# A fused attention and ternary feed-forward layer on eight cores: the weight-sum loads gated by later progress, and one add moved between engines

**Trace summary.** The page is one execution under the profiler, slowest core; times in us unless marked ns, Lnnn a source line. Parts: engine busy times, 40 slices in busy tenths (PEclk is TensorE's granted clock), DMA queues, the critical chain, the costliest instruction groups (busy, mean ns, idle before and its releaser), DMA issues.

```text
span 1421.9 us, 18654 instructions; the slowest of 8 cores (1397.5 to 1421.9 us)
## 1 busy us (share of the span) xinstructions
PE 1089.8 (77%) x6529; PEld 726.0 (51%) x6529; DVE 572.9 (40%) x826; ACT 573.4 (40%) x752; POOL 429.0 (30%) x240
## 2 busy tenths in 40 slices
PE   1766777686647767889355789999999977699996
PEld 0223677676637753334133556777777733244442
DVE  0003000303000012583766556786767887432234
ACT  0000331022413225520357675777863455654421
POOL 4887878888831000000411111001100002700000
PEclk9999889999957888999777789999999998789998
DMA  9999999999959997896059777888863265864214
GB/s 292 332 336 329 330 333 298 277 311 262 298 191 313 325 304 255 266 303 228 1 192 297 264 280 237 287 279 272 281 207 117 75 237 197 304 210 148 89 60 178
DMA packets 62192, 348.20 MB, mean 245 GB/s; under 512 B 7453, under 2 KB 7837, under 8 KB 26141
## 3 DMA queue, kind: packets, MB, share of 16 engines
q1 hardware_dynamic: 40965, 203.86, 44.0%
q0 software_dynamic: 21136, 143.14, 30.6%
HBM read 329.67 MB, written 17.83 MB: 244 GB/s over the span
## 4 chain that ended last, share of the span: by engine, by line
PE 35%; DMA 26%; POOL 12%; ACT 9%; DVE 9%; issue 8%; DVEq 0%; ACTq 0%; POOLq 0%; SPq 0%
DMA mem<-x_full 14%; PE pb L880 13%; POOL mem L510 12%; PE pb L819 8%; DMA mem<-wv 5%; PE pb L836 4%; PE pb L717 4%; ACT mem L1476 3%; DMA mem<-wdn 3%; PE pb L729 2%; PE pb L696 2%; DMA mem<-wup 2%; DVE mem L1078 2%; DMA mem<-wo 2%; DMA mem<-xo_t 1%
## 5 line engine op out<-in xcount | busy, mean ns | idle before, releaser
L510 POOL TENSOR_TENSOR mem<-mem 128x2048 f32<-128x2048 f32 x63 | 284.1, 4510 | 48.4 <-DMA mem<-x_full 47.5
L819 PE MATMUL pb<-mem 128*128 128x256 bf16 x2048 | 244.1, 279 | 15.6 <-ACT mem L1476 13.2
L880 PE MATMUL pb<-mem 128*128 128x512 fp8e4 x1024 | 230.3, 387 | 27.3 <-ACT mem L1476 26.7
L819 PEld LDWEIGHTS pb<-mem 128*128 128x128 fp8e4 x2048 | 202.9, 100 | 57.0 <-issue 22.2
L880 PEld LDWEIGHTS pb<-mem 128*128 128x128 bf16 x1024 | 100.8, 99 | 155.6 <-issue 41.1
L1476 ACT ACTIVATE mem<-mem 128x2048 fp8e4<-128x2048 f32 x64 | 126.0, 1993 | 62.8 <-DVE mem L1078 62.8
L1456 ACT ACTIVATE mem<-mem 128x2048 f32<-128x2048 f32 x60 | 114.3, 1906 | 86.5 <-DMA mem<-wup 66.1
L836 PE MATMUL pb<-mem 128*128 128x512 bf16 x512 | 125.3, 389 | 11.3 <-DVE mem L1240 11.3
L565 PE MATMUL pb<-mem 128*104 128x512 f32 x128 | 67.0, 674 | 62.7 <-DMA mem<-wq 62.7
L1078 DVE TENSOR_SCALAR mem<-mem 128x2048 f32<-128x2048 f32 x64 | 85.1, 1348 | 27.1 <-DMA mem<-wdn 21.6
L696 PE MATMUL pb<-mem 128*128 128x104 f32 x512 | 72.7, 312 | 27.0 <-DMA mem<-wv 25.8
(11 more groups left out here) (149 smaller groups left out, 1249.3 us busy)
## 6 DMA issues: line engine op xcount, KB each, us to landing
mem<-x_full POOLq DMA_DIRECT2D x64, 1024.0 KB, 12.9
mem<-wup POOLq DMA_DIRECT2D x32, 1024.0 KB, 13.0
mem<-wdn POOLq DMA_DIRECT2D x32, 1024.0 KB, 7.5
mem<-wdn SPq DMA_DIRECT2D x32, 1024.0 KB, 6.7
mem<-wup SPq DMA_DIRECT2D x28, 1024.0 KB, 9.2
mem<-wup_park SPq DMA_DIRECT2D x96, 256.0 KB, 5.5
mem<-wq SPq DMA_DIRECT2D x16, 1024.0 KB, 14.9
mem<-wk_t SPq DMA_DIRECT2D x16, 1024.0 KB, 14.8
```

Of the source, the lines that this page charges most:

```text
L510: g_x.up(gp.tensor_tensor(acc[:, :], acc[:, :], xsl[i][:, :], AX.add), ("x", j))
L819: mm = te.matmul(pb[b][:, i * 256:(i + 1) * 256], ups[up_slot(n)][:, cc * 128:(cc + 1) * 128], xq[:, cc * T + q * 256:cc * T + (q + 1) * 256],
L880: mm = te.matmul(pb[t][:, :], hq[t][:, fc * 128:(fc + 1) * 128], w8d[i % 16][:, j * 512:(j + 1) * 512], start=(fc == 0), stop=(fc == NFCH ...
```

**Starting point.**

| | us |
|---|---|
| Time, median of 3 runs | 1416.88 |
| Lowest and highest run | 1416.07 and 1477.9 |
| The profiled execution's own time | 1423.47 |
| Its span, the slowest core (core 0) | 1421.9 |
| Spans of the eight cores | 1397.5 to 1421.9 |
| Busy in the span: TensorE, VectorE, ScalarE, GpSimd | 1089.8, 572.9, 573.4, 429.0 |
| Mean DMA rate over the span, one core | 245 GB/s |

**Reference program.**

```python
def fwht(x): ...                       # normalized Walsh-Hadamard transform, last axis
def act_quant(x, bits):                # one scale per token
    scale = 127 / clip(max(abs(x), axis=-1), EPS)
    return clip(round(x * scale), -127, 127) / scale
def weight_quant(w):                   # one scale for the whole matrix
    scale = clip(mean(abs(w)), EPS)
    return clip(round(w / scale), -1, 1) * scale
def hbitlinear(x, w): return act_quant(fwht(x)) @ weight_quant(w).T

# scores are multiplied by a mask: row i has entries i..i+9 if i % 10 == 0, else none,
# so a row without entries has the plain mean of all values as its context
a = softmax(q @ k.T / sqrt(128) * mask) @ v @ wo + bo
x = layernorm(x + a)                                  # x: 8192 x 2048
h = square(relu(hbitlinear(x, w_up)))                 # w_up: 4096 x 2048
y = layernorm(x + hbitlinear(h, w_down))              # w_down: 2048 x 4096
```

**Modification.**

- The sum loads begin with the last one in the list (its buffer is the accumulator of the input rows), and so all wait for the matmul `cs` that reads it. Loads 0 to 2 follow freely; loads 3 to 10 wait also for steps of the Hadamard transform, loads 11 to 16 for the output-weight chunks 53, 55, ... 63; the rest again for buffers alone.
- ScalarE's sums are moved in its program to fit: three before the context bias, the rest up to the spreads of the first tiles. The total, the scale and the first four roundings and signs come after the quantization of tiles 0 and 1.
- VectorE adds the mean row to all eight tiles; GpSimd adds none.
- The buffers of quantized tiles 0 and 1 move, and SyncE loads up chunk 4 into the place set free before the store of the band, no longer after the second tile's transposes. Chunks 4 to 14 use five buffers in turn, not six from chunk 9 on.
- `late(m)` handles one tile in each of pairs 0 to 4, and quantization and transposes come one pair later.

```diff
@@ -36,7 +36,7 @@
 WSLOT = [1, 2, 0, 3]
-UPSLOT = WSLOT + [5, 1, 2, 0, 3, 4]
+UPSLOT = (WSLOT + [5]) * 2 + WSLOT + [4]
@@ -255,7 +255,7 @@
         hm = at(R3, D)
-        q16 = [at(o, D, F16) for o in (196608, 200704)] + \
+        q16 = [at(o, D, F16) for o in (122880, 126976)] + \
             [at(t % 2 * 4096, D, F16) for t in range(2, NT)]
@@ -319,7 +319,7 @@
         def slot_up(j):
-            return UPSLOT[j] if j < 10 else UPSLOT[4 + (j - 10) % 6]
+            return UPSLOT[j] if j < 15 else UPSLOT[9 + (j - 15) % 6]
@@ -410,22 +410,20 @@
                 weights(i)
+            def up_load(j):
+                if j == 4:
+                    sp.wait_ge(v_z.sem, v_z["ol", 15])
+                elif j == 14:
+                    sp.wait_ge(v_z.sem, v_z["add", NT - 1])
+                else:
+                    sp.wait_ge(a_w.sem, a_w["sgn", 0, j - 5 if j < 14 else j - 6])
+                d_wq[slot_up(j)].dma(sp.dma_start(
+                    out=wst[slot_up(j)][:, :], in_=wup_d[j]), j)
+
+            up_load(4)
             sp.wait_ge(v_at.sem, v_at["band"])
             d_bp.dma(sp.dma_start(out=band_park, in_=band[:, :]), "all")
-
-
-            def up_load(j):
-                if j == 4:
-                    sp.wait_ge(p_z.sem, p_z["xq", 1, 1])
-                elif j == 9:
-                    sp.wait_ge(v_z.sem, v_z["add", 3])
-                    sp.wait_ge(g_z.sem, g_z["add", NT - 1])
-                else:
-                    sp.wait_ge(a_w.sem, a_w["sgn", 0, j - 5 if j < 9 else j - 6])
-                d_wq[slot_up(j)].dma(sp.dma_start(
-                    out=wst[slot_up(j)][:, :], in_=wup_d[j]), j)
-
-            for j in range(4, 32):
+            for j in range(5, 32):
                 up_load(j)
@@ -513,23 +511,22 @@
             gp.wait_ge(g_x.sem, g_x["x", NX - 1])
-            for s in range(32):
+            for s in [31] + list(range(31)):
                 i = s % 3 if s < 28 else WSLOT[s - 28]
...
                     gp.wait_ge(a_w.sem, a_w["abs", 0, s - 3])
-                if s == 10:
+                if 3 <= s < 11:
+                    gp.wait_ge(p_z.sem, p_z["hx", (s - 3) // 2,
+                                            (s - 3) % 2 * 4])
+                elif 11 <= s < 17:
+                    gp.wait_ge(p_at.sem, p_at["w", 53 + 2 * (s - 11)])
+                if s == 0:
                     gp.wait_ge(p_at.sem, p_at["ET", 3])
...
                                          in_=wup_d[SUMS[s]]), s)
-            for t in range(4, NT):
-                if t == 4:
-                    gp.wait_ge(v_z.sem, v_z["out", NT - 1])
-                    gp.wait_ge(a_z.sem, a_z["hm", 3])
-                g_z.up(gp.tensor_tensor(hx[t][:, :], hx[t][:, :], hm[:, :],
-                                        AX.add), ("add", t))
             for j in range(32):
@@ -770,7 +767,6 @@
-            wsum(0, 4)
             te.wait_ge(v_z.sem, v_z["hb"])
@@ -797,6 +793,7 @@
             flip_x(1)
+            wsum(0, 4)
@@ -860,8 +857,8 @@
                     had2(*block_at(m))
-                if 5 <= m < 11:
-                    flip_x(m - 3)
+                if 6 <= m < 12:
+                    flip_x(m - 4)
                 if m in flip_at:
@@ -1119,12 +1116,14 @@
                 outer(t)
-            for s in range(28, 32):
+            def kept(s):
                 i = WSLOT[s - 28]
...
                                         apply_absolute_value=True))
+
+            kept(31)
             ve.wait_ge(d_bo.sem, d_bo["all"])
@@ -1137,7 +1136,6 @@
                     AX.subtract), ("bl", k))
-            wsum(0)
             for g in (1, 3):
@@ -1154,8 +1152,6 @@
             v.up(ve.memset(fb[:, 0:1], 0.0), "hb")
-            wscl(0, pb[4])
-
             def shift(t):
@@ -1165,10 +1161,7 @@
             def peak(t):
-                if t < 4:
-                    ve.wait_ge(v_z.sem, v_z.seen["add", t])
-                else:
-                    ve.wait_ge(g_z.sem, g_z["add", t])
+                ve.wait_ge(v_z.sem, v_z.seen["add", t])
                 v_z.up(ve.tensor_reduce(zmax[:, t:t + 1], hx[t][:, :], AXL.X,
@@ -1200,28 +1193,29 @@
             def late(m):
-                if m < 2:
-                    shift(m + 2)
-                    peak(m + 2)
-                elif m < 4:
-                    peak(2 * m)
-                    peak(2 * m + 1)
-                elif m == 4:
+                if m < 5:
+                    shift(m + 3)
+                    peak(m + 3)
+                elif m == 5:
                     scales(2, NT)
-                if 4 <= m < 10:
-                    quant(m - 2)
+                if 5 <= m < 11:
+                    quant(m - 3)
             shift(0)
-            wround(0, 0)
-            wround(0, 1)
+            peak(0)
             shift(1)
-            peak(0)
             peak(1)
...
             quant(1)
-            wround(0, 2)
-            wround(0, 3)
+            shift(2)
+            peak(2)
+            for s in range(28, 31):
+                kept(s)
+            wsum(0)
+            wscl(0, pb[4])
+            for j in range(4):
+                wround(0, j)
@@ -1478,7 +1472,7 @@
             se.wait_ge(v_at.sem, v_at["consts"])
-            for s in range(14):
+            for s in range(3):
                 wabsum(0, s)
@@ -1505,35 +1499,37 @@
                 own_high(cc)
-                if cc % 2:
-                    wabsum(0, 14 + cc // 2)
             keep_x(0)
...
                 own_high(cc)
-            for s in range(18, 22):
-                wabsum(0, s)
+            wabsum(0, 3)
+            wabsum(0, 4)
             for cc in range(12, 16):
                 own_high(cc)
+            wabsum(0, 5)
+            wabsum(0, 6)
             keep_x(2)
-            for s in range(22, 28):
+            for s in range(7, 16):
                 wabsum(0, s)
-
             for k in range(4):
...
                      ("bh", k))
+            wabsum(0, 16)
             for g in (0, 2):
...
                                    pb[4 + g][:, :], ACT.Copy), ("bf", g))
+                wabsum(0, 17 + g // 2)
+            wabsum(0, 19)
+            wabsum(0, 20)
             for ns in range(4):
...
             def spread(t):
-                sg = v_z if t < 4 else g_z
-                se.wait_ge(sg.sem, sg["add", t])
+                se.wait_ge(v_z.sem, v_z["add", t])
                 if t == 2:
@@ -1558,25 +1554,26 @@
             def late(m):
-                if m < 2:
-                    spread(m + 2)
-                elif m < 4:
-                    spread(2 * m)
-                    spread(2 * m + 1)
-                elif m == 4:
+                if m < 5:
+                    spread(m + 3)
+                elif m == 5:
                     root(2, NT)
-                if 5 <= m < 11:
-                    ints(m - 3)
+                if 6 <= m < 12:
+                    ints(m - 4)
             spread(0)
+            wabsum(0, 21)
+            wabsum(0, 22)
             spread(1)
-            wsign(0, 0)
-            wsign(0, 1)
+            wabsum(0, 23)
             root(0, 2)
+            spread(2)
+            for s in range(24, 28):
+                wabsum(0, s)
             ints(0)
             ints(1)
-            wsign(0, 2)
-            wsign(0, 3)
+            for j in range(4):
+                wsign(0, j)
```

**After the run.** Run time went down by 1.1%.

The changed kernel took 1403.61 us (median of four executions), against 1417.24 us before: a ratio of 0.989, 95% interval 0.986 to 0.992. Measured again beside a later experiment it was 1398.7 us against 1419.1 us: 0.985, interval 0.983 to 0.987. So it is faster, by 1.1 to 1.5%, and not by the 2.8% that was forecast. The profiled executions took 1423.47 us before and 1403.73 us after. Executions in which one die ran visibly slower than the other are left out of all ratios.

What follows compares the result with a forecast made beforehand. From the value weights to the end of the output weights, transfers, not TensorE, were taken as the bound. Terms of -30 - 10 - 3 + 3 = -40 us gave 1377 us, range 1358 to 1402 us.

Steps and rivals of the forecast that it cites:

- 3 us lost at the end of the attention part: From the output weights to the pairs: added tail less what the pairs return, net about 0 to 3 us lost.
- The gain by the value weights: Sixteen value chunks, freed of sum loads, go nearer TensorE's pace: 38 us, counted as 30 for a clock of 0.81.
- The gain up to the end of the output weights: Own-token chunks lose competing sum loads, about 10 us; rest of the Hadamard transform and output weights, 3 us.
- The tail: After the output weights: some fourteen sum loads at 3.4 us, 48 us; first pair about 10 us later against band's end.
- three adds more ahead of the first pair and four in the pairs: VectorE's extra adds, on its early path and in the pairs, were claimed to fit beside ScalarE.
- What the pairs should return: Up pairs: chunk 4 already there shrinks the 16.41 us wait for up chunks to a few, returning most delay.
- The strongest way to the other side: After output weights: sums at 6.2 us each, ScalarE's evictions queue behind, costing 50 us and more; 0.08 for slower.

**Why the prediction was wrong.**

The forecast was 1377 us, 40 us less than before, as the sum of 30 us in the value weights, 13 us in the Hadamard transform and the output weights, and 3 us lost at the end of the attention part. The measured time was 1403.61 us, 13.6 us less than before. The direction was right; the size was two to three times too large (the changed kernel, measured again on another occasion, was 20.4 us under the kernel before).

**Main cause.** Holding the sum loads back frees the queues for the value weights and gives 37.4 us there, about as forecast, but makes the scale of the up weights the last thing ready before the first up pair. The stretch from the last output-weight matmul to the first pair grew from 54.2 to 76.4 us. With eleven of the late sums left out, and nothing else changed, it was 56.6 us: 19.8 of the 22.2 us are the price of those sums. The other 2.4 are what is left of two terms that nearly cancel (8.9 us gained, 7.6 lost, below) and of 3.7 us that no run takes apart. That run came to 0.969 of the kernel before, the changed kernel to 0.989 and 0.985.

**The gain by the value weights (forecast 30 us, about right).** It was 37.4 us as the median of the cores, close to the 38 us that the prediction had for TensorE's own pace before it took some off for a clock of 0.81: six of the eight cores had 1.00 there, and two had 0.81 and took 69.1 us. With the loads no longer held back, and ScalarE's sums in their old places, the sixteen chunks took 96.0 us instead of 61.2, so the competition of the sum loads for the queues is shown as the cause. The Trainium skill, page "Trainium Kernel Development and Optimization", section "Key Constraints", says that transfers issued from several engines' queues run on the same DMA engines and interleave; the trace agrees, with the DMA share at 0.99 while SyncE's weights and GpSimd's sum loads ran together, and 0.76 on core 1 once the latter were held.

**The gain up to the end of the output weights (forecast 13 us: 10 for the own-token chunks, 3 for the rest).** This term is not borne out. The stretch took 143.9 us before, and 136.4 after, 7.5 less; but in the changed kernel measured again it took 142.2, and with the loads no longer held back 138.8. No run shows a gain here that comes from the change.

**The tail (forecast: first pair 10 us later against the band's end).** This term failed: measured from the last output-weight matmul it was 22.2 us. It was worked out as fourteen loads at 3.4 us each, 48 us, the pace of sums whose loads arrive in turn, as if ScalarE did nothing else. The fifteen loads took 65.6 us on the slowest core, 4.4 us each. One part of this is that ScalarE's program puts the square root and the square sum of the third tile between the sums of chunks 23 and 24. That square sum waited 8.98 us for VectorE, GpSimd's queue of loads stood for 13.86 us behind it, and the DMA share fell to 0.32. With four sums moved ahead of that square sum the stretch fell from 76.4 to 67.2 us and the time to 1391.4 us, 0.979 of before. So about 9 us of the 20 are this order. The other 10.6 (67.2 less 56.6) stay with the eleven sums and their loads: about 7 ahead of the first transposes, where sums stand among ScalarE's evictions and square sums, and about 4 behind them. Whether the loads or the sums set these, no run tells.

**What the tail hides.** The change moves two more things, and they nearly cancel. It takes four adds off GpSimd, beside which three small operations of VectorE had taken 1.04, 4.34 and 4.35 us instead of 0.16 to 0.17 each: with those adds cut to two columns in the kernel before, and nothing else changed, the first pair came 45.3 us after the output weights instead of 54.2, 8.9 us earlier, and the time was 0.993 of before (0.988 to 0.998). And it moves the last three sums, the scale and four roundings behind the quantization of the first tiles and behind the third tile's add. With the loads no longer held back and the rest of the change left in, the first pair came after 54.6 us, and the gap from the first transposes to it was 18.3 us, against 5.6 before, though no load was late; with the scale put back early as well, the gap was 5.6 and the first pair came after 47.0 us. So the late scale costs 7.6 us. The former of these two kernels took 0.998 of the time before (0.994 to 1.002), the latter 0.990 (0.986 to 0.994). So without the holding back the rest of the change nets nothing. The prediction had neither term: it spoke of VectorE's longer program and not of what GpSimd's adds cost it. It also counted three adds more ahead of the first pair and four in the pairs; by the program it is one more ahead of it and three in the pairs.

**What the pairs should return (forecast: most of the delay).** The prediction held that chunk 4, loaded early, would shrink a wait of 16.41 us for up chunks. That step failed. The 16.41 us were the length of a transfer in the chain of waits; the engine that used the chunks, VectorE, had idled only 5.2 us for them, and after the change 4.4 us, at chunks 14 and 15 instead. From the first pair to the down matmuls the kernel took 422.6 us before and 422.0 after.

**The strongest way to the other side, as the prediction named it,** was that sums run slowly and ScalarE's evictions queue behind them, for 1430 us or more. Both the queue that it named and one the other way round were there, at a far smaller price: with the eleven sums left out the last eviction of the mean row came 1.7 us earlier, and the way from the first square sum to the square root was 4.6 us shorter; the sums that stood behind the third square sum cost 9 us.

**What stays open.** The medians of the cores add up to 23.3 us, the profiled executions differ by 19.7 and the medians of the times by 13.6 and 20.4. Without the second stage, whose 7.5 us did not repeat (1.7 in the second measurement), the medians add up to 15.8 us. The time is that of the slowest core, and the cores of one execution end up to 24 us apart, before and after (1397.5 to 1421.9, 1377.8 to 1402.2 us). Which core ends last varies, and no run isolates it.

**What to carry to other kernels.**

Loads that are held back so that others go faster still have a deadline: add up the whole chain behind the last of them (load, sum, total, scale, rounding, sign) and see what else stands in the program order of the engine that frees their buffers, for one wait in that program stops the queue of loads. A transfer in the chain of waits is not a wait: its price is the idle time of the engine that needs it. And when a change moves several things, measure them apart; here holding back the loads freed 37.4 us in the value weights, taking the adds off GpSimd freed 8.9, the late scale cost 7.6, and the late sums took 19.8 back. And a stage that differs by 5.8 us between two executions of one kernel can hardly show a gain of 7.5.

**What the runs showed of the hardware.**

Small VectorE operations took as long as GpSimd's adds of 128x2048 elements let them: two tensor-tensor operations on 128x2 elements took 1.04 and 4.34 us and a tensor-scalar operation 4.35 us, against 0.16 to 0.17 us when the adds had two columns. The reciprocal just ahead of them, still beside the adds (704.08 us), took 0.17 us and was not held, nor were the tensor reductions (2.28 us each beside the adds, 2.29 in the kernel after), nor another tensor-scalar operation on 128x2 elements beside the adds (0.16 us at 700.82). The Trainium skill, page "SBUF — State Buffer", section "Who interferes with whom", says that a VectorE instruction with two SBUF inputs contends with a GpSimd instruction that reads SBUF, that tensor-scalar can, and that tensor reductions never do. The trace agrees for the tensor-tensor operations and the reductions; of the two tensor-scalar operations one was held and one not, and no run shows why.

TensorE's granted clock differed between cores in the same stretch. After the change, from 430 to 475 us, it was 0.81 on cores 0 and 1 and 1.00 on the other six, while TensorE was busy nearly throughout (43.78 to 45.00 us of 45); the windows of core 1 and of core 4:

```profile
430.00:475.00 45.00, 45.00 (x340) 45.00 (x339) 0.00 (x0) 2.00 (x2) 0.00 (x0) 0.81 0.73 247
```

```profile
430.00:475.00 45.00, 44.83 (x401) 44.69 (x401) 0.00 (x0) 0.00 (x0) 0.00 (x0) 1.00 0.85 289
```

340 matmuls on the one, 401 on the other in 45 us. The value weights took 69.1 us on core 1 against 61.2 as the median; core 1 was the one that ended last. 1.00 is the upper of the two levels, 2.4 GHz; 0.81 lay between it and 1.2 GHz, and was the same in every 5 us from 430 to 475 us.
